# A graph layer with residual and layer norm on one core: more single-row loads on SyncE, and in another order

## The chip, the core and the metric

One core of a Trainium2 chip runs the whole kernel. Its engines are TensorE (PE; PEld is its weight load), VectorE (DVE), ScalarE (ACT), GpSimd (POOL) and SyncE (SP), which only issues transfers. The metric is the device time of one execution in microseconds (us); lower is better.

## What is computed

```python
# x (100000,128) f32; src, dst (25000,) int32, edges sorted by dst
edge_input = concat([x[src], x[dst]])
h = relu(edge_input @ msg_w1 + msg_b1)
messages = segment_sum(h @ msg_w2 + msg_b2, dst, num_segments=100000)
u = relu(concat([x, messages]) @ upd_w1 + upd_b1)
y = x + u @ upd_w2 + upd_b2
out = (y - mean(y)) / sqrt(var(y) + 1e-5)        # row by row
```

Every row of x goes through the update. Only rows that some edge points to get a message, so the kernel updates all 100,000 rows as if they had none, and in addition computes the row anew for each edge and writes that result over the first one.

## The kernel before

The nodes are cut into 49 groups of 2048 (128 partitions x 16 rows), the edges into 49 groups of 512 (4 columns of 128 edges). In step t (0 to 49) PE, ACT and DVE work on node group t and on edge group t-1. Each engine has its own program, written out in order; semaphores tie them together.

- **POOL** fetches the rows that the edges name, with one indirect DMA for 128 of them (line 871): for each edge group g four columns of source rows (`gather_src`) and four of destination rows (`gather_dst`). After them it writes the finished rows of edge group g-6 with four indirect DMAs (`scatter_group`, line 897). The rings `src_x`, `dst_x` and `edge_z` hold 8 groups. The scatter of group g waits until the plain store of node group g+1 has landed (`z_stored`), since the plain store would otherwise overwrite it.
- **SP** runs steps of its own. In step t it loads node group t+3 (`load_x`, line 263, 1 MB, waits until DVE has used the buffer), loads the flags that tell where a destination goes on (`load_same`, line 269, edge group t+2, a broadcast to 128 partitions), fetches some single rows of x (`gather_by_row`), and stores node group t-2 (`store`, line 283, 1 MB, waits for ACT and DVE to have normalised it). `node_x` and `node_z` are rings of 4, so node group t+4 can be written only when the store of group t has landed.
- **Single rows.** For some edge groups the fourth source column is left out by POOL and fetched by SP, row by row, 0.5 KB each: a register load of n row numbers from `list_rows` (line 286, TENSOR_LOAD), and then for each row two small instructions and a DMA (line 290). `BY_ROW` lists these groups: 8, 14, 20, 26, 32 and 38. A column is spread over the six steps in front of its group, 24, 20, 24, 20, 20 and 20 rows (`BY_ROW_STEPS`). In SP's steps 2 to 37 there are thus rows in every step. The last group (48) has a column with 40 edges for source and destination; both go by row in steps 42 to 45 (`BY_ROW_LAST`), 20 rows each.

What a text below calls "store", "load", "flags" and "rows" are SP's lines 283, 263, 269 and 290; "the number load" is line 286.

Of the kernel before, what the change touches and what calls it, by code (L numbers as in the profile page):

```python
# [13 lines left out]
P = 128  # L14
QUAD = 4
# [3 lines left out]
EDGES = W  # L19
NQ = ROWS // QUAD  # L20
RING = 4
AHEAD = 8
# [6 lines left out]

BY_ROW_STEPS = (24, 20, 24, 20, 20, 20)  # L30
BY_ROW_LAST = 42

# [7 lines left out]
def gnn_resnorm(nc, x, src, dst, msg_w1, msg_b1, msg_w2, msg_b2, upd_w1, upd_b1, upd_w2, upd_b2, out):  # L40
# [17 lines left out]
    assert 0 < REST_ROWS <= 2 * BY_ROW_STEPS[1] and sum(BY_ROW_STEPS) == P  # L58
    BY_ROW = [g for g in range(AHEAD, GROUPS - 2 * len(BY_ROW_STEPS) + 2, len(BY_ROW_STEPS))]
    assert BY_ROW[-1] <= BY_ROW_LAST and BY_ROW_LAST + 4 < GROUPS - 1  # L60
# [12 lines left out]
    def has_nodes(t):  # L73
        return 0 <= t < GROUPS
# [21 lines left out]
    with ExitStack() as ctx:  # L96
# [6 lines left out]
        def sems(name, n):  # L103
            return [sem(f"{name}{q}") for q in range(n)]
# [62 lines left out]
        def early(tile, q, n, dt):  # L167
# [24 lines left out]
            sem(n) for n in ("lists_f", "lists_turned", "tables_made", "flags_made"))  # L192
        x_in, z_stored, same_in = sems("x_in", RING), sems("z_stored", RING), sems("same_in", RING)
        all_in, falls_made, falls_max, falls_added, unsorted_made = (
# [26 lines left out]
        def wait(eng, s, value):  # L221
            if value > 0:
                eng.wait_ge(s, value)
# [33 lines left out]
        def _(sp):  # L257
# [7 lines left out]
            def load_same(g):  # L265
                q = g % RING
                wait(sp, sum_done, g - RING + 1)
                row = goes_on[EDGES * g:EDGES * (g + 1)].rearrange("(a w) -> a w", a=1).partition_broadcast(P)
                sp.dma_start(same[:, q, :], row).then_inc(same_in[q], 16)

            def store(t):
                q = t % RING
                sp.wait_ge(act_normed, t + 1)
                sp.wait_ge(dve_normed, t + 1)
                if t == 0:

                    full = (NODES - SHORT) // ROWS
                    for a, b in ((0, full // 8 * 8), (full // 8 * 8, full)):
                        rows = out[a * ROWS:b * ROWS, :].rearrange("(p j) f -> p j f", j=ROWS)
                        sp.dma_start(rows, node_z[a:b, q]).then_inc(z_stored[q], 16)  # L280
                    return
                rows = out[first_node(t):first_node(t) + NODES, :].rearrange("(p j) f -> p j f", j=ROWS)
                sp.dma_start(rows, node_z[:, q]).then_inc(z_stored[q], 16)

            def rows_by_row(to, c, what, first, n, done):
                _, index = nc.values_load_multi_w_load_instructions(
                    list_rows[c % P:c % P + 1, c // P, what, first:first + n], engines=[mybir.EngineType.SP],
                    min_val=0, max_val=N - 1, skip_runtime_bounds_check_because="it is the number of a row of x")
                for p in range(n):
                    sp.dma_start(to[first + p:first + p + 1, :], x[bass.ds(index[p], 1), :]).then_inc(done, 16)  # L290

            def gather_by_row(t):
                for k, g in enumerate(BY_ROW):
                    part = t - (g - len(BY_ROW_STEPS))
                    if 0 <= part < len(BY_ROW_STEPS):
                        if part == 0:

                            sp.wait_ge(turned, turn_place[g - AHEAD + 1, "src"] + 1)
                        rows_by_row(src_x[:, g % AHEAD, QUAD - 1, :], QUAD * g + QUAD - 1, SRC,
                                    sum(BY_ROW_STEPS[:part]), BY_ROW_STEPS[part], src_by_row[k % 2])  # L300
                part, g = t - BY_ROW_LAST, GROUPS - 1
                if 0 <= part < 4:
                    if part == 0:
                        sp.wait_ge(turned, turn_place[g - AHEAD + 1, "src"] + 1)
                    if part == 2:
                        sp.wait_ge(z_done, out_place[g - AHEAD + 1, "edge"] + 1)
                    to, what = (src_x, SRC) if part < 2 else (dst_x, DST)
                    half = REST_ROWS // 2
                    rows_by_row(to[:, g % AHEAD, QUAD - 1, :], COLS - 1, what, part % 2 * half,
                                REST_ROWS - half if part % 2 else half, rest_by_row)  # L310

# [44 lines left out]
            load_same(0)  # L356
            load_same(1)
            load_x(2)
            sp.wait_ge(lists_in, 16 * 6)
            for t in range(STEPS + 2):  # L360
                if has_nodes(t + 3):
                    load_x(t + 3)
                if 2 <= t + 2 < GROUPS:
                    load_same(t + 2)
                gather_by_row(t)
                if has_nodes(t - 2):
                    store(t - 2)
# [280 lines left out]
        def _(dve):  # L648
# [60 lines left out]
            def sum_edges(t):  # L709
                g = t - 1  # L710
                dve.wait_ge(m_done, t)
                dve.wait_ge(same_in[g % RING], 16 * (g // RING + 1))
                wait(dve, sum_done, g)
# [322 lines left out]
```

## Time and profile before

| | us |
|---|---|
| median of 3 runs | 755.3 (754.67 to 757.84) |
| the profiled execution, its own time | 754.14 |
| its span | 752.5 |
| granted TensorE clock, mean over the span | 0.979 of 2.4 GHz |

The time has some 1.6 us around the span. The profile gives for each engine how long it was busy, who waited for whom, and the chain of work that ended last. SP is an issuing engine: its transfers stand in the timeline with the time that the issue took, not the transfer. "issue" as the releaser of a wait is time in which an engine waited for nothing that the profile shows.

### The profile page before, as it was taken

Reading aid. Unit: us, or ns where it says so; the run is one execution under the profiler, and the core shown is the slowest. Engines: PE = TensorE matmul, PEld = TensorE weight load, DVE = VectorE, ACT = ScalarE, POOL = GpSimd, SP = SyncE. Lnnn points to the kernel's source line nnn. Section 1 sums busy time; section 2 is a strip of 40 time slices with the busy share of each in tenths; the row PEclk is TensorE's granted clock in tenths of the full one; section 3 lists DMA queues with packets and bytes.
Section 4 is the critical chain, followed back from the end, with each engine's and each line's share of the span. In section 5 each row is a group of like instructions: output and inputs, shape, how many; then the busy total and the mean of one; then the engine's idle time right before and its main releaser. Section 6 shows DMA issues by size and latency. Waiting matters only on the chain.

```text
span 752.5 us, 17330 instructions
## 1 busy us (share of the span) xinstructions
PE 699.6 (93%) x4521; PEld 581.8 (77%) x4521; DVE 686.9 (91%) x1505; ACT 653.1 (87%) x1429; POOL 568.5 (76%) x591
## 2 busy tenths in 40 slices
PE   2999999999999999999999999999999989799930
PEld 1788888888888888888888888888888878688720
DVE  4799999999999999999999999999999989699940
ACT  1699999999999999999999999999999989699860
POOL 6777677777777777777777777777777777777776
PEclk9999999999999999999999999999999999999975
DMA  6847656655755675575576466566659655554341
GB/s 163 290 132 223 217 174 234 215 178 196 242 192 169 210 234 184 180 250 197 172 247 210 171 217 241 171 212 209 208 175 367 212 188 189 174 177 149 119 159 41
DMA packets 46260, 148.41 MB, mean 197 GB/s; under 512 B 15536, under 2 KB 24274, under 8 KB 33619
## 3 DMA queue, kind: packets, MB, share of 16 engines
q1 hardware_dynamic: 25489, 110.80, 41.8%
q0 software_dynamic: 18560, 36.49, 15.7%
q8 instruction: 37, 0.61, 0.3%
q14 instruction: 62, 0.51, 0.2%
q10 hardware_dynamic: 2112, 0.01, 0.2%
HBM read 84.71 MB, written 64.30 MB: 198 GB/s over the span
## 4 chain that ended last, share of the span: by engine, by line
PE 74%; POOL 15%; issue 7%; DMA 2%; POOLq 1%; DVE 1%; SPq 0%; ACT 0%; ACTq 0%
PE out_ps L438 23%; PE turned_ps L398 14%; POOL out L897 6%; PE pre_ps L406 6%; PE out_ps L425 6%; PE pre_ps L403 5%; PE pre_ps L404 5%; POOL src_x L871 5%; PE edge_ps L457 4%; POOL dst_x L871 4%; PE edge_ps L403 4%; PE edge_ps L406 4%; PE edge_ps L404 4%; DMA dst_x<-in_x,dst_t 1%; DMA list_rows<-dst_pad 1%
## 5 line engine op out<-in xcount | busy, mean ns | idle before, releaser
L568 ACT ACTIVATE node_z<-node_z,shift,scale 128x128 f32<-128x128 f32 x735 | 303.0, 487 | 0.0
L897 POOL DMA_INDIRECT out<-edge_z,out_t x196 | 195.9, 999 | 62.1 <-issue 61.2
L871 POOL DMA_INDIRECT dst_x<-in_x,dst_t x187 | 179.4, 959 | 57.0 <-issue 54.6
L871 POOL DMA_INDIRECT src_x<-in_x,src_t x181 | 176.4, 975 | 55.2 <-issue 50.0
L438 PEld LDWEIGHTS out_ps<-w_out,node_u 128*128 128x128 f32 x1568 | 207.6, 193 | 6.9 <-ACT node_u L550 0.7
L438 PE MATMUL out_ps<-w_out,node_u 128*128 128x128 f32 x1568 | 207.7, 276 | 0.1
L675 DVE BATCH_NORM_STATS2 stats<-node_z 128x6 f32<-128x256 f32 x392 | 149.7, 424 | 1.8
L654 DVE TENSOR_TENSOR node_xT<-turned_ps,node_xT 128x512 fp32r<-128x512 f32 x196 | 134.4, 686 | 9.5 <-ACT node_xT L542 3.3
L670 DVE TENSOR_TENSOR node_z<-out_ps,node_x 128x512 f32<-128x512 f32 x196 | 133.4, 680 | 4.8 <-PE out_ps L438 4.2
L550 ACT ACTIVATE node_u<-pre_ps,b_u 128x512 f32<-128x512 f32 x196 | 133.6, 682 | 3.7 <-PE pre_ps L406 3.3
L542 ACT ACTIVATE node_xT<-turned_ps 128x512 fp32r<-128x512 f32 x196 | 114.8, 586 | 8.1 <-PE turned_ps L398 8.1
L398 PE MATMUL turned_ps<-ident,node_x 128*128 128x128 f32 x784 | 118.1, 274 | 0.0
L403 PE MATMUL pre_ps<-node_xT,upd_parts 128*128 128x512 f32 x196 | 114.1, 582 | 0.0
L398 PEld LDWEIGHTS turned_ps<-ident,node_x 128*128 128x128 f32 x784 | 96.8, 141 | 16.6
L425 PE MATMUL out_ps<-b_parts,ones 128*128 128x512 bf16 x245 | 94.2, 384 | 0.0
L406 PE MATMUL pre_ps<-node_xT,upd_parts 128*128 128x512 f32 x196 | 82.6, 421 | 0.2 <-DVE node_xT L654 0.2
L404 PE MATMUL pre_ps<-node_xT,upd_parts 128*128 128x512 f32 x196 | 77.1, 393 | 0.0
L714 DVE TENSOR_TENSOR_SCAN summed<-same,summed,edge_m 128x512 f32<-128x512 bf16 x48 | 61.0, 1271 | 2.1 <-ACT edge_m L580 2.1
L556 ACT ACTIVATE edge_u<-edge_pre,b_u 128x512 f32<-128x512 f32 x49 | 35.5, 724 | 30.9 <-DVE edge_pre L722 30.9
L695 DVE TENSOR_SCALAR edge_z<-edge_z,scale,shift 128x128 f32<-128x128 f32 x196 | 61.8, 390 | 0.0
L438 PE MATMUL out_ps<-w_out,edge_u 128*128 128x128 f32 x392 | 52.9, 279 | 4.1 <-ACT edge_u L556 4.1
L406 PEld LDWEIGHTS pre_ps<-node_xT,upd_parts 128*128 128x128 f32 x196 | 36.9, 188 | 23.6 <-DVE node_xT L654 17.1
(95 smaller groups left out, 966.6 us busy)
## 6 DMA issues: line engine op xcount, KB each, us to landing
node_x<-in_x SPq DMA_DIRECT2D x49, 1024.0 KB
out<-node_z SPq DMA_DIRECT2D x48, 1024.0 KB, 5.1
src_x<-in_x SPq DMA_DIRECT2D x808, 0.5 KB
same<-goes_on SPq DMA_DIRECT2D x49, 128.0 KB
out<-edge_z,out_t POOLq DMA_INDIRECT x196
dst_x<-in_x,dst_t POOLq DMA_INDIRECT x187
src_x<-in_x,src_t POOLq DMA_INDIRECT x181
out<-node_z SPq DMA_DIRECT2D x1, 832.0 KB
```

The lines of the kernel that those rows point to most:

```text
L398: c = pe.transpose(turned_ps[:, bank, j * P:(j + 1) * P], rows[:, q, first + j, :], ident[:, :])
L403: pe.matmul(to, weight[LOW], xT[:, HIGH, :], start=start, stop=False)
L404: pe.matmul(to, weight[HIGH], xT[:, HIGH, :], start=False, stop=False)
L406: return pe.matmul(to, weight[HIGH], xT[:, LOW, :], start=False, stop=stop)
L425: pe.matmul(out_ps[:, place % 2, :], ones[:, :], b_parts[:, :], start=True, stop=False, skip_group_check=True)
L438: y = pe.matmul(out_ps[:, bank, j * P:(j + 1) * P], u[:, j * P:(j + 1) * P], w_out[:, :], start=False, stop=(j == QUAD - 1), skip_group_ch ...
L550: act.activation(node_u[:, k % 2, :], pre_ps[:, k % 2, :], ACT.Relu, bias=b_u[:, :]).then_inc(u_done, 1)
L568: scaled = act.activation(z, z, ACT.Identity, bias=shift[:, t % 2, b:b + 1], scale=scale[:, t % 2, b:b + 1])
L654: dve.tensor_tensor(to[:, LOW, :], turned_ps[:, place % 2, :], to[:, HIGH, :], ALU.subtract).then_inc(low_made, 1)
L675: s = dve.bn_stats(stats[:, t % 2, b0 + j:b0 + j + 2, :].rearrange("p b s -> p (b s)"), z[:, j:j + 2, :].rearrange("p b f -> p f b"))
L871: pool.indirect_dma_start(to[:, j, :], None, x[:, :], bass.IndirectOffsetOnAxis(ap=index[:, c + j:c + j + 1], axis=0)).then_inc(done, 16)
L897: pool.indirect_dma_start(out[:, :], bass.IndirectOffsetOnAxis(ap=index[:, j:j + 1], axis=0), rows[:, j, :], None, bounds_check=N - 1, oob ...
```

## The change

Four things are edited, all of them in SP's program and in what goes with it:

- A column goes over five steps, 28, 24, 28, 24 and 24 rows. `BY_ROW` becomes 8, 13, 18, 23, 28, 33, 38, 43 (eight columns instead of six), so SP fetches 1024 rows for them instead of 768, in its steps 3 to 42, and POOL has two gathers fewer. The last group's rows move to steps 43 to 46.
- The number load for step t+1 is issued at the end of step t, behind the wait for the normalised node group and ahead of the store. Before, it came behind the store, the load and the flags, right ahead of the rows.
- The flags come for two edge groups with one DMA, in every second step.
- The DMA of a single row has the argument `bounds_check=None`.

```diff
-BY_ROW_STEPS = (24, 20, 24, 20, 20, 20)
-BY_ROW_LAST = 42
+BY_ROW_STEPS = (28, 24, 28, 24, 24)
+BY_ROW_LAST = 43
...
-    BY_ROW = [g for g in range(AHEAD, GROUPS - 2 * len(BY_ROW_STEPS) + 2, len(BY_ROW_STEPS))]
+    BY_ROW = [g for g in range(AHEAD, BY_ROW_LAST + 1, len(BY_ROW_STEPS))]
...
             def load_same(g):
-                q = g % RING
-                wait(sp, sum_done, g - RING + 1)
-                row = goes_on[EDGES * g:EDGES * (g + 1)].rearrange("(a w) -> a w", a=1).partition_broadcast(P)
-                sp.dma_start(same[:, q, :], row).then_inc(same_in[q], 16)
+
+                q, n = g % RING, min(2, GROUPS - g)
+                wait(sp, sum_done, g - RING + 2)
+                row = goes_on[EDGES * g:EDGES * (g + n)].rearrange("(a w) -> a w", a=1).partition_broadcast(P)
+                sp.dma_start(same[:, q:q + n, :].rearrange("p g w -> p (g w)"), row).then_inc(same_in[q // 2], 16)
+
+            def normed(t):
+                sp.wait_ge(act_normed, t + 1)
+                sp.wait_ge(dve_normed, t + 1)
...
-                for p in range(n):
-                    sp.dma_start(to[first + p:first + p + 1, :], x[bass.ds(index[p], 1), :]).then_inc(done, 16)
...
+            def rows_by_row(to, index, first, done):
+                for p, i in enumerate(index):
+                    sp.dma_start(to[first + p:first + p + 1, :], x[bass.ds(i, 1), :], bounds_check=None).then_inc(done, 16)
...
             for t in range(STEPS + 2):
                 if has_nodes(t + 3):
                     load_x(t + 3)
-                if 2 <= t + 2 < GROUPS:
-                    load_same(t + 2)
-                gather_by_row(t)
+                if (t + 1) % 2 == 0 and 2 <= t + 1 < GROUPS:
+                    load_same(t + 1)
+                gather_by_row(rows)
+                if has_nodes(t - 2):
+                    normed(t - 2)
+                rows = numbers_of(t + 1)
                 if has_nodes(t - 2):
                     store(t - 2)
```

`numbers_of(t)` is the number load of step t with the place that its rows go to; `gather_by_row(rows)` waits for the ring at a column's first part, as before, and issues the rows.

SP around its steps 2 and 3, before. `list_rows` holds the row numbers, `node_z` what is stored, `same` the flags:

```order
L280 DMA out<-node_z 104x2048
L280 DMA out<-node_z 2x2048
L263 DMA node_x<-in_x 128x2048
L269 DMA same<-goes_on 128x512
L286 TENSOR_LOAD list_rows
L290 ISA
L290 DMA src_x<-in_x 1x128
```

The same place in the changed program:

```order
L289 TENSOR_LOAD list_rows
L283 DMA out<-node_z 104x2048
L283 DMA out<-node_z 2x2048
L263 DMA node_x<-in_x 128x2048
L270 DMA same<-goes_on 128x1024
L296 ISA
L296 DMA src_x<-in_x 1x128
```

The number load stands ahead of the store, the flags' DMA is twice as wide, and the first row stands directly behind the flags (directly behind the load in the steps without flags). A single row is one fused register instruction and one DMA in both programs.

POOL at edge groups 13 and 14 before (the rows between belong to the scatter of group 7 and to branches that are not taken here):

```order
L871 DMA src_x<-in_x,src_t 128x128 x4
L871 DMA dst_x<-in_x,dst_t 128x128 x4
L902 TENSOR_LOAD far
L918 COMPARE_AND_BRANCH
L897 DMA out<-edge_z,out_t 100000x128 x4
...
L871 DMA src_x<-in_x,src_t 128x128 x3
```

and with the change:

```order
L887 DMA src_x<-in_x,src_t 128x128 x3
L887 DMA dst_x<-in_x,dst_t 128x128 x4
L918 TENSOR_LOAD far
L934 COMPARE_AND_BRANCH
L913 DMA out<-edge_z,out_t 100000x128 x4
...
L887 DMA src_x<-in_x,src_t 128x128 x4
```

The group with three source gathers is now 13 instead of 14. Over the whole program POOL has nine such groups (48 included) instead of seven; all else on POOL, PE, ACT and DVE stands as it stood.

## Rows read from the trace of the kernel before

**Rows 1.** The page: busy time and share of each engine, and the chain by engine.

```profile
PE 699.6 (93%) x4521; PEld 581.8 (77%) x4521; DVE 686.9 (91%) x1505; ACT 653.1 (87%) x1429; POOL 568.5 (76%) x591
...
PE 74%; POOL 15%; issue 7%; DMA 2%; POOLq 1%; DVE 1%; SPq 0%; ACT 0%; ACTq 0%
```

**Rows 2.** Who waited for whom: us in total, times, longest us.

```profile
POOL out L897 <- issue: 61.2, 193, 2.6
POOL dst_x L871 <- issue: 57.0, 187, 0.3
...
PE turned_ps L398 <- DMA dst_x<-in_x,dst_t: 6.3, 4, 3.8
...
DVE node_z L670 <- DMA out<-node_z: 0.5, 1, 0.5
```

**Rows 3.** Timeline of POOL: start, duration in us, what [idle before <-releaser].

```profile
77.43 1.00 POOL L897 DMA_INDIRECT out<-edge_z,out_t  x1 [2.61 <-issue]
...
525.41 0.94 POOL L871 DMA_INDIRECT src_x<-in_x,src_t  x1 [0.30 <-issue]
526.66 0.95 POOL L871 DMA_INDIRECT src_x<-in_x,src_t  x1 [0.30 <-issue]
...
749.24 0.97 POOL L897 DMA_INDIRECT out<-edge_z,out_t  x1 [0.30 <-issue]
```

**Rows 4.** Line 283 (store) between 69 and 71 us: who waited, its landing.

```profile
  POOL out L897: 2.6, 1
...
DMA to landing us min/median/max: 5.9/5.9/5.9
```

**Rows 5.** The chain in order of time: one PE group of steps 36, 37, 46.

```profile
522.86 0.89 PE out_ps L438 x8
536.96 0.89 PE out_ps L438 x8
...
672.43 0.89 PE out_ps L438 x8
```

**Rows 6.** Timeline of SP's issues: start, time to the last one's end, how many.

```profile
62.00 8.14 SPq L290 DMA_DIRECT2D src_x<-in_x  x20
70.23 0.37 SPq L283 DMA_DIRECT2D out<-node_z  x1
...
302.87 0.38 SPq L283 DMA_DIRECT2D out<-node_z  x1
...
303.78 0.68 SPq L269 DMA_DIRECT2D same<-goes_on  x1
308.37 10.12 SPq L290 DMA_DIRECT2D src_x<-in_x  x24
318.59 0.38 SPq L283 DMA_DIRECT2D out<-node_z  x1
```

**Rows 7.** Register loads, ns min/median/max: at 43.7, at 608.7, from 230 on, POOL's.

```profile
L286 SPq TENSOR_LOAD <-list_rows x1: 1633/1633/1633, 43.7 to 43.7; - x1
...
L286 SPq TENSOR_LOAD <-list_rows x1: 1387/1387/1387, 608.7 to 608.7; - x1
...
L286 SPq TENSOR_LOAD <-list_rows x23: 2894/3523/4092, 231.9 to 550.4; - x23
...
L902 POOLq TENSOR_LOAD <-far x9: 286/288/1019, 609.2 to 709.4; - x9
```

**Rows 8.** Timeline of SP: a burst of six, and a load later on.

```profile
563.24 0.37 SPq L283 DMA_DIRECT2D out<-node_z  x1
...
564.14 0.82 SPq L269 DMA_DIRECT2D same<-goes_on  x1
565.06 1.34 SPq L283 DMA_DIRECT2D out<-node_z  x1
...
567.24 0.73 SPq L269 DMA_DIRECT2D same<-goes_on  x1
...
638.24 0.35 SPq L263 DMA_DIRECT2D node_x<-in_x  x1
```

More of the change, by code:

```diff
@@ L192, in gnn_resnorm @@
             sem(n) for n in ("lists_f", "lists_turned", "tables_made", "flags_made"))
-        x_in, z_stored, same_in = sems("x_in", RING), sems("z_stored", RING), sems("same_in", RING)
+        x_in, z_stored, same_in = sems("x_in", RING), sems("z_stored", RING), sems("same_in", RING // 2)
         all_in, falls_made, falls_max, falls_added, unsorted_made = (
@@ L265, in load_same @@
             def load_same(g):
-                q = g % RING
-                wait(sp, sum_done, g - RING + 1)
-                row = goes_on[EDGES * g:EDGES * (g + 1)].rearrange("(a w) -> a w", a=1).partition_broadcast(P)
-                sp.dma_start(same[:, q, :], row).then_inc(same_in[q], 16)
+                q, n = g % RING, min(2, GROUPS - g)
[5 more added lines that the diff above has]
+                sp.wait_ge(dve_normed, t + 1)
             def store(t):
                 q = t % RING
-                sp.wait_ge(act_normed, t + 1)
-                sp.wait_ge(dve_normed, t + 1)
                 if t == 0:
@@ L283, in store, with load_numbers @@
                 sp.dma_start(rows, node_z[:, q]).then_inc(z_stored[q], 16)
-            def rows_by_row(to, c, what, first, n, done):
+            def load_numbers(c, what, first, n):
                 _, index = nc.values_load_multi_w_load_instructions(
@@ L288, in rows_by_row, with numbers_of @@
                     min_val=0, max_val=N - 1, skip_runtime_bounds_check_because="it is the number of a row of x")
-                for p in range(n):
-                    sp.dma_start(to[first + p:first + p + 1, :], x[bass.ds(index[p], 1), :]).then_inc(done, 16)
-            def gather_by_row(t):
+                return index
+            def rows_by_row(to, index, first, done):
+                for p, i in enumerate(index):
+                    sp.dma_start(to[first + p:first + p + 1, :], x[bass.ds(i, 1), :], bounds_check=None).then_inc(done, 16)
+            def numbers_of(t):
                 for k, g in enumerate(BY_ROW):
@@ L295, in gather_by_row @@
                     if 0 <= part < len(BY_ROW_STEPS):
[L296 to L300, printed above, removed]
+                        first = sum(BY_ROW_STEPS[:part])
+                        index = load_numbers(QUAD * g + QUAD - 1, SRC, first, BY_ROW_STEPS[part])
+                        return src_x[:, g % AHEAD, QUAD - 1, :], index, first, src_by_row[k % 2], g if part == 0 else None, "src"
                 part, g = t - BY_ROW_LAST, GROUPS - 1
                 if 0 <= part < 4:
[L303 to L307, printed above, removed]
-                    half = REST_ROWS // 2
-                    rows_by_row(to[:, g % AHEAD, QUAD - 1, :], COLS - 1, what, part % 2 * half,
-                                REST_ROWS - half if part % 2 else half, rest_by_row)
+                    half = REST_ROWS // 2
+                    to, what, name = (src_x, SRC, "src") if part < 2 else (dst_x, DST, "dst")
+                    index = load_numbers(COLS - 1, what, part % 2 * half, REST_ROWS - half if part % 2 else half)
+                    return to[:, g % AHEAD, QUAD - 1, :], index, part % 2 * half, rest_by_row, g if part % 2 == 0 else None, name
+                return None
+            def gather_by_row(rows):
+                if rows is None:
+                    return
+                to, index, first, done, new, name = rows
+                if new is not None and name == "src":
+                    sp.wait_ge(turned, turn_place[new - AHEAD + 1, "src"] + 1)
+                if new is not None and name == "dst":
+                    sp.wait_ge(z_done, out_place[new - AHEAD + 1, "edge"] + 1)
+                rows_by_row(to, index, first, done)
             def lists(name):
@@ L356, in _ @@
             load_same(0)
-            load_same(1)
             load_x(2)
             sp.wait_ge(lists_in, 16 * 6)
+            rows = numbers_of(0)
             for t in range(STEPS + 2):
@@ L711, in sum_edges @@
                 dve.wait_ge(m_done, t)
-                dve.wait_ge(same_in[g % RING], 16 * (g // RING + 1))
+                dve.wait_ge(same_in[g % RING // 2], 16 * (g // RING + 1))
                 wait(dve, sum_done, g)
```

## The prediction, made before the changed kernel ran

> **What bounds the kernel now.** I read the busy shares first. PE has 93% and POOL only 76%, and the chain that ended last is put down to PE for 74% [rows 1]. That looks like a kernel bound by TensorE, and it is not the whole truth. The table of waits says that POOL is idle in front of nearly each of its indirect DMAs, never for another engine but for "issue", 0.3 us at a time, with one wait of 2.6 us [rows 2]. In its timeline a gather starts 1.25 us after the one before, of which 0.94 is busy and 0.30 issue; the last DMA starts at 749.24 of 752.5 us [rows 3]. So POOL works without a pause from its first gather to the end, and its idle share is the fixed price of issuing. The reader should see two clocks side by side. PE makes a step in 536.96 - 522.86 = 14.1 us; from there to 672.43 are nine more steps, which at 14.1 would take 126.9 us and took 135.5, so late in the kernel PE stands about 8.6 us behind its own pace, part of it in four waits for gathered rows, 6.3 us in all [rows 2, 5]. POOL needs twelve DMAs a group, some 15.3 us, with eight groups of lead to eat up. **The end is POOL's**: whatever shortens PE's path alone by a few us changes nothing, and a DMA taken from POOL counts in full.
>
> Only one thing makes POOL wait. Its first scatter starts at 77.43 after 2.61 us of idle time [rows 3], and the store that SP issued at 70.23 lands 5.9 us later, at 76.1, with POOL as the one who waited for it, 2.6 us [rows 4, 6].
>
> SP is the third clock. A step with 24 rows lasted 318.59 - 302.87 = 15.7 us [rows 6]: store, load and flags until 304.46, the number load until the first row at 308.37, rows until 318.49. That is longer than PE's 14.1; steps with 20 rows are shorter. From the store of group 1 at 70.23 to that of group 35 at 563.24 [rows 6, 8] SP took 493.0 us for 34 steps, 14.5 each, where PE took 34 x 14.1 = 479.4: stores came 13.6 us later against their step than at the start. What SP loses shows in the ring of `node_z`: once, DVE waited 0.5 us for a store [rows 2]. SP reaches its limit, but only in the last of these steps.
>
> **The change, part by part.**
>
> *Two gathers fewer on POOL.* 2 x 1.25 = 2.5 us, all of it on the path: **-2.5**.
>
> *The bound.* Before and after, a single row is the same fused register instruction and the same DMA instruction, field for field; the built DMA carries the same operands with and without the argument. A row therefore costs what it did: 24 rows took 10.12 us, 0.42 each [rows 6]. I take **0**. If the argument did save something on SP, 0.05 us a row would be 1.3 us a step, which would be margin and no gain, since POOL is the end.
>
> *The number load.* Alone it cost 1.39 us for 20 numbers and 1.63 for 24 [rows 7], so 0.06 us a number; 28 cost an estimated 1.88. Behind store, load and flags it cost 2.9 to 4.1 us, 3.5 in the median [rows 7]. The reason is visible on another engine: POOL's load of a single value takes 288 ns, but 1019 when it falls 2.3 us behind a store. It is the read that the store's transfer holds up. Ahead of the store it should cost its 1.63 to 1.88 again, about 2 us less a step. It now also stands in front of the store: where SP has waited for the normalised group, the store goes out 1.6 to 1.9 us later.
>
> The Trainium skill, page "DMA: Bandwidth & Descriptors", section "Latency and other measured facts", puts the floor of such a load at about 600 ns. Here the 288 ns decide, and the sum above goes by rows.
>
> *Flags for two groups.* One DMA in every second step; it took 0.68 us there [rows 6] and 0.82 in the burst [rows 8]; half of it with the gap is up to 0.5 us a step on SP. Its wait asks for the same count of sums as before.
>
> *Rows.* 28 cost 11.7 and 24 cost 10.0 us. **SP's step** then has store and load 0.9 (302.87 to 303.78), first register instruction 0.15, waits 0.1, half the flags 0.5, and 11.7 + 1.9 or 10.0 + 1.6: 15.2 with 28 rows, 13.3 with 24. Two and three of them make a mean of **14.05 us, just PE's 14.1**, if nothing holds up the rows. All of this lies beside POOL's work. Its cover is the ring: the 13.6 us that stores could slip before DVE felt it, of which the first store takes 1.3 (below). Another 8.6 us can be lost by PE before POOL is late. Over 40 steps with rows, 12.3 + 8.6 = 20.9 us is **0.5 us a step**. Up to a mean of 14.6 SP costs nothing; each 0.1 us above it costs 4 us.
>
> *The first store.* Step 3 had 20 rows behind a number load and ended with the store at 70.23. Now step 2 has no rows, and step 3 has 28: load and flags as before from 57, rows from 58.0 to 69.8, the number load of 24 (1.63), store at 71.6. POOL's first scatter waits for it, so **+1.3**. Bounds: 0 if the rows run a little faster, +3 if they are held up.
>
> *The store's new neighbours.* Rows are issued right behind store and load. No step of the kernel before does this, so the cost of it is bounded: 0 by the load at 638.24, which was issued 2.2 us behind a store in 0.35 us, and by the register load above, whose delay is that of a read, which a row doesn't do; the other end is the burst behind the store at 563.24. There the third DMA took 0.82, the fourth 1.34, and the last of four 0.73, where a store alone took 0.38 and the late load 0.35 [rows 6, 8]: from 564.14 to 567.97, 3.8 us for four, instead of 1.9 at the 0.45 to 0.5 that store and load took each. If rows fare the same, a step loses 1.4 us beyond the sum. Nearest to a row I take the load at 638.24, since a row is 0.5 KB into one partition and the burst's DMAs go to 128, and put the loss at 0 to 0.5 us. I hold this value least firmly of all.
>
> One rule speaks against the edit as such. In the trace a row costs SP 0.42 us and 128 of them 53 us, against 1.25 us of POOL. The Trainium skill, page "DMA: Bandwidth & Descriptors", section "Rules for kernel authors", advises to coalesce small transfers, as under 64 KB one pays mostly overhead; its fixed cost of about 2 us for each DMA (section "Anatomy of one DMA") would make 28 rows 56 us. The trace disagrees: rows overlap, and 24 took 10.12.
>
> **Sum:** 754.14 - 2.5 + 1.3 = 752.9 us for the profiled execution. The median of the runs shown is 1.2 us above it: **754.1**.
>
> **The rivals.**
>
> *A. Rows behind a store are held up as in the burst.* SP's step becomes 14.05 + 1.4 = 15.45. The ring's slack is gone by about step 13, from there PE waits for stores at SP's pace, and POOL with it. 40 x (15.45 - 14.1) = 54 us, less the 20.9 that are free: +33 at most, and 2.5 us less for POOL's two gathers: about **785**. For it: the third DMA in a row behind a store and a load was slow, 0.68 and 0.82 us [rows 6, 8]. Against it: the 0.35 us at 638.24. It decides from 0.5 us a step on.
>
> *B. A small hold-up,* 0.5 to 0.9 us a step (a few slower rows): 0 to 16 us, so 755 to 771, most likely **760**.
>
> *C. The argument does something after all, or the first store is not later.* Then the gain is the full 2.5 us, 752.8. This is within 0.5% too. For a gain of more than 3.8 us POOL would have to lose three DMAs or become faster in issuing, and I see nothing for that.
>
> *D. The rows of a column land too late.* The last part of a column goes out ahead of the store of the group four steps back, and the ring lets that store be no later than DVE needs it, in the first half of the PE step that turns the rows. Before, columns went the same way, and the table of waits names four waits of PE for POOL's gathers [rows 2] and none for SP's rows. It fails only where A holds too, and then costs no more than A.
>
> **How the numbers follow.** About 0.5% (3.8 us) is what a measurement of this kernel can tell from no change. The forecast (with C) has 0.52, A 0.27, B 0.15; 0.06 is left for causes on the fast side that I don't see. Within 0.5% (751.5 to 759.1) lie the forecast and a few parts of B: 0.54. Slower is 0.40, faster 0.06. Most of what is likely lies in the forecast's own range, 752 to 758. For eight in ten the range must reach over B and most of A: 751.5 to 786.
>
> **What would show it.** In the profile after: POOL still at 1.25 us a gather, its first scatter near 78.7; the number load at 1.6 to 1.9 us in all steps; rows at 0.42 us from the first on; SP's steps at 13.3 and 15.2 us; no waits of DVE for stores. If A holds, the first rows behind a store are 0.7 us or more apart, DVE waits for stores in most steps from about 13 on, and PE's steps are 15 us long. The prediction is wrong if POOL is not the end: if PE's chain carries waits for stores, or if the first scatter is later by more than 3 us.

## The result, and the profile after

| | before | after |
|---|---|---|
| median, us | 756.57 (754.67 to 758.24, 4 runs) | 764.62 (764.27 to 766.68, 4 runs) |
| ratio | | 1.0113, interval 1.0078 to 1.0147 |
| the profiled execution, its span | 754.14, 752.5 | 764.93, 763.3 |

The change makes the kernel 1.1% slower. The forecast was 754.1 us, a little faster than before, with a range of 751.5 to 786.0: the time lies in the range, on the side of rival B, but it moved the other way.

Who waited for whom, after (us in total, times, longest us); VectorE and TensorE:

```profile
DVE node_z L686 <- DMA out<-node_z: 24.7, 21, 2.9
...
PE edge_ps L422 <- DVE src_xT L670: 11.6, 11, 2.1
```

The first row is what matters. VectorE waited for a store once, for 0.5 us, before [rows 2]; now it waits 21 times, 24.7 us in all, and TensorE waits behind it. The ring of stored groups has run dry: all four buffers hold groups whose store is not over. Where that starts is seen in the busy time of each engine, here in two of four stretches:

```profile
core 0: us, PE busy (x) PEld busy (x) DVE busy (x) ACT busy (x) POOL busy (x), PEclk, DMA share, GB/s
100.00:290.00 190.00, 188.85 (x1222) 159.11 (x1244) 185.70 (x405) 178.48 (x393) 144.31 (x148) 1.00 0.60 203
290.00:660.00 370.00, 355.21 (x2212) 288.06 (x2253) 338.20 (x737) 323.66 (x711) 283.52 (x284) 1.00 0.59 196
```

Until 290 us TensorE is busy almost without a gap. In the 370 us from there to 660 it lacks 14.8 us, at the same granted clock of 1.00. Two starts of a step lie in that stretch, those of steps 20 and 44, and behind them that of step 48 (timeline of PE, a turn of node_x opens a step):

```profile
294.89 0.38 PE L414 MATMUL turned_ps<-ident,node_x 128*128 128x128 f32 x2
...
657.70 0.38 PE L414 MATMUL turned_ps<-ident,node_x 128*128 128x128 f32 x2
...
714.26 0.49 PE L414 MATMUL turned_ps<-ident,node_x 128*128 128x128 f32 x3
```

The 24 steps take 362.8 us, 15.1 each instead of 14.1 [rows 5]. They lose 24.4 us together, about what VectorE waited; the idle time of 14.8 shows only a part of that. The pace of 15.1 is SyncE's: its timeline of issues shows where a step goes. The columns are start, time to the end of the last issue, and how many.

```profile
58.44 0.36 SPq L263 DMA_DIRECT2D node_x<-in_x  x1
...
59.49 11.75 SPq L296 DMA_DIRECT2D src_x<-in_x  x28
73.00 0.38 SPq L286 DMA_DIRECT2D out<-node_z  x1
...
357.28 0.38 SPq L286 DMA_DIRECT2D out<-node_z  x1
357.71 0.42 SPq L263 DMA_DIRECT2D node_x<-in_x  x1
358.17 0.91 SPq L270 DMA_DIRECT2D same<-goes_on  x1
359.27 12.46 SPq L296 DMA_DIRECT2D src_x<-in_x  x28
373.57 0.37 SPq L286 DMA_DIRECT2D out<-node_z  x1
373.99 0.42 SPq L263 DMA_DIRECT2D node_x<-in_x  x1
374.60 10.85 SPq L296 DMA_DIRECT2D src_x<-in_x  x24
387.49 0.37 SPq L286 DMA_DIRECT2D out<-node_z  x1
```

From the store at 357.28 to the one at 387.49 two steps take 30.2 us, 15.1 each. From store 1 at 73.00 to store 40, at 659.32, 39 steps take 586.3, 15.03 each; the prediction's sum said 14.05. Where the extra microsecond sits is seen in single rows, taken out of the runs of 24 and of 28 above, the first ones of each:

```profile
374.60 0.72 SPq L296 DMA_DIRECT2D src_x<-in_x  x1
375.51 0.93 SPq L296 DMA_DIRECT2D src_x<-in_x  x1
376.62 0.23 SPq L296 DMA_DIRECT2D src_x<-in_x  x1
...
359.27 1.00 SPq L296 DMA_DIRECT2D src_x<-in_x  x1
360.45 0.28 SPq L296 DMA_DIRECT2D src_x<-in_x  x1
```

A row's issue takes 0.23 us and comes every 0.41 us once the run flows. Of a run that a store opens, the third and the fourth DMA as a rule take 0.7 to 1.0 instead: two rows (0.72, 0.93) in a step without flags, the flags (0.91) and a row (1.00) in a step with them. The load right behind the store is issued in its usual 0.42, and about 3 us behind the store it is over. I call this the **hold**; it costs some 1.2 us a step. Before the change SyncE met it too, in each of its steps with rows between 100 and 560 us: the flags stood third, and the number load behind them paid 2 us. The flags' own row before the change (ns, min/median/max) shows it:

```profile
L269 SPq DMA_DIRECT2D same<-goes_on x32: 677/915/1256, 100.1 to 549.4; - x32
```

The 0.68 us that the prediction read at 303.78 is the shortest of these 32; the median is 0.92, where flags that are not held take 0.45 (at 638.65 before the change, at 368.91 in run 10 below).

The number load did what the prediction said in the median; the longest, 2.13 us, is over its 1.9 (ns, min/median/max):

```profile
L289 SPq TENSOR_LOAD <-list_rows x44: 1382/1698/2131, 51.3 to 695.4; - x44
```

GpSimd no longer works without a pause to the end: behind its DMA at 745.84 it waits for the landing of the last plain store.

```profile
751.03 0.97 POOL L913 DMA_INDIRECT out<-edge_z,out_t  x1 [4.22 <-DMA out<-node_z]
```

### The profile page after: what moved, and what is told of

Same layout as the page of the kernel before. It is cut to its first block and busy times, and to the rows that moved or that the text cites. A ratio compares the mean times of both kernels' runs of the same rounds, so it can differ in the third digit from the quotient of the medians.

```text
span 763.3 us, 17997 instructions
## 1 busy us (share of the span) xinstructions
PE 704.9 (92%) x4440; PEld 580.2 (76%) x4521; DVE 686.1 (90%) x1505; ACT 653.4 (86%) x1429; POOL 572.3 (75%) x589
## 5 line engine op out<-in xcount | busy, mean ns | idle before, releaser
L913 POOL DMA_INDIRECT out<-edge_z,out_t x196 | 201.5, 1028 | 69.6 <-issue 64.7
L887 POOL DMA_INDIRECT src_x<-in_x,src_t x179 | 173.7, 970 | 54.6 <-issue 48.8
L686 DVE TENSOR_TENSOR node_z<-out_ps,node_x 128x512 f32<-128x512 f32 x196 | 133.6, 682 | 28.1 <-DMA out<-node_z 24.7
L591 ACT ACTIVATE edge_h<-edge_ps,b_h 128x512 f32<-128x512 f32 x49 | 33.7, 687 | 35.7 <-PE edge_ps L422 34.9
L441 PE MATMUL out_ps<-b_parts,ones 128*128 128x512 bf16 x164 | 63.2, 385 | 0.0
```

Of the source, the lines that this page charges most:

```text
L686: dve.tensor_tensor(z, out_ps[:, place % 2, :].rearrange("p (j f) -> p j f", j=QUAD), rows, ALU.add).then_inc(z_done, 1)
L887: pool.indirect_dma_start(to[:, j, :], None, x[:, :], bass.IndirectOffsetOnAxis(ap=index[:, c + j:c + j + 1], axis=0)).then_inc(done, 16)
L913: pool.indirect_dma_start(out[:, :], bass.IndirectOffsetOnAxis(ap=index[:, j:j + 1], axis=0), rows[:, j, :], None, bounds_check=N - 1, oob ...
```

## The experiments

The theory after reading the two traces: with 25.6 rows a step and the hold, SyncE's step is 15.0 us, over TensorE's 14.1; the ring of four gives out at about step 20 and TensorE goes at SyncE's pace. The rivals: the new order of SyncE's program costs something by itself; the ring alone is at fault; the argument made rows slower; the hold belongs to one kind of DMA or one queue. Each ratio below is against the kernel before, run beside the experiment; its median was 755.1 to 756.2 us there.

**1. The changed kernel with the old plan of columns.**

```diff
-BY_ROW_STEPS = (28, 24, 28, 24, 24)
-BY_ROW_LAST = 43
+BY_ROW_STEPS = (24, 20, 24, 20, 20, 20)
+BY_ROW_LAST = 42
...
-    BY_ROW = [g for g in range(AHEAD, BY_ROW_LAST + 1, len(BY_ROW_STEPS))]
+    BY_ROW = [g for g in range(AHEAD, GROUPS - 2 * len(BY_ROW_STEPS) + 2, len(BY_ROW_STEPS))]
```

> The changed kernel with the old column plan: six steps with 24, 20, 24, 20, 20, 20 rows, six columns, last group from step 42. Number load ahead of the store and flags for two groups stay. Theory (SP's pace): SP's mean step falls from 15.05 to about 13.1 us (3.7 rows a step fewer at 0.42, and a number load shorter by 0.2), under PE's 14.1, so DVE does not wait for stores any more and PE is late only for POOL's gathers, as before the change. POOL has its 580 DMAs again. Time within 2 us of the kernel before, 754 to 758. Rival (the new order itself, or flags in pairs, costs the 8 us): the time stays at 762 or more.

Measured: 753.96 us, ratio 0.9968 (0.9948 to 0.9988). The loss comes with the plan of columns; the order, the flags and the argument together make the kernel a little faster than it was. The timeline of SyncE shows why the hold does no harm here:

```profile
351.15 0.37 SPq L286 DMA_DIRECT2D out<-node_z  x1
354.19 0.36 SPq L263 DMA_DIRECT2D node_x<-in_x  x1
354.74 8.46 SPq L296 DMA_DIRECT2D src_x<-in_x  x20
```

Behind the store SyncE is early and waits 3 us until it may load. By then the hold is over, and 20 rows take 8.46 us, 0.42 each. Where it waits for less, part of the hold is left: with the load 1.91 us behind the store at 394.61, the flags still take 0.71. Over the steps it is some 0.2 us instead of 1.3, and SyncE has the time. A SyncE with time to spare hardly sees the hold; one without time pays it in each step. With this plan VectorE waits for no store, and GpSimd's wait ahead of its first scatter shrinks from 2.61 [rows 3] to 1.23 us (timeline of POOL):

```profile
76.93 1.00 POOL L913 DMA_INDIRECT out<-edge_z,out_t  x1 [1.23 <-issue]
```

**2. The number load back behind the store.**

```diff
-            rows = numbers_of(0)
...
-                gather_by_row(rows)
+                gather_by_row(numbers_of(t))
...
-                rows = numbers_of(t + 1)
```

> The changed kernel with the number load back in its old place, behind store, load and flags, ahead of the rows. Theory: the load of 24 to 28 numbers is held up by the store's transfer (some 2 us) in place of the rows (some 1.1 us), so SP's mean step goes from 15.05 to about 16.1 us, and as SP already sets the pace, 40 steps cost about 40 us: near 800. Rival (what is held up is SP as such, for a time counted from the store, whatever comes next): the number load would hide in the hold as well as the rows do, the step stays at 15.1 and the time at 764.

Measured: 813.16 us, ratio 1.0765 (1.0723 to 1.0806). With the same plan, moving the number load ahead of the store is worth 48 us. The load's own row (ns, min/median/max):

```profile
L289 SPq TENSOR_LOAD <-list_rows x44: 1651/3774/4611, 58.8 to 746.6; - x44
```

The median is 3.77 us instead of 1.70, 2.1 more a step. Stores 1 to 40 come every 16.22 us instead of 15.03, 1.2 more, so the rows pay some 0.9 less of the hold. The pace is near the 16.1 expected; the time is 13 us above the expected 800; 39 steps of 1.2 us more make 46 of the 48.

**3. Without the argument.**

```diff
-                    sp.dma_start(to[first + p:first + p + 1, :], x[bass.ds(i, 1), :], bounds_check=None).then_inc(done, 16)
+                    sp.dma_start(to[first + p:first + p + 1, :], x[bass.ds(i, 1), :]).then_inc(done, 16)
```

> The changed kernel without the argument bounds_check=None at the single rows. Theory: the two programs hold the same instructions with the same fields, so the time is that of the changed kernel, 764 to 766, and a row still takes 0.41 us. Rival (the argument does save time on SP): rows would take longer here, and each 0.02 us a row would cost about 0.5 us a step and 20 us in all.

Measured: 763.16 us (762.15 to 766.04), ratio 1.0107 (1.007 to 1.0144), beside 1.0113 for the change: no difference.

**4. A ring of five stored groups.**

```diff
+Z_RING = 5
...
-        node_z = sb("node_z", [P, RING, ROWS, P])
+        node_z = sb("node_z", [P, Z_RING, ROWS, P])
```

(and the same in each index and wait of `node_z` and `z_stored`)

> The changed kernel with a ring of five buffers for node_z instead of four, nothing else. Theory (PE is late because DVE waits for a free node_z buffer, which SP's late stores free): a fifth buffer gives 14 us more slack, which SP's loss of 0.95 us a step uses up only near the last step with rows; DVE's waits for stores fall from 24.7 us to under 5, and the time falls to POOL's end, 752 to 757. The load of x (27 us ahead) may become the next wait. Rival (PE is late for the transfers of rows or for contention of data): the ring changes nothing, 764.

Measured: 759.88 us, ratio 1.0056 (1.0036 to 1.0077): half of the loss is left, and the expected 752 to 757 was missed. The first step of the expectation came true, since no wait of VectorE for a store is in the table. What took its place (waits of TensorE, then one of them in its timeline, and a stretch behind it):

```profile
PE turned_ps L415 <- issue: 14.0, 5, 5.7
...
433.97 1.09 PE L415 MATMUL turned_ps<-ident,src_x 128*128 128x128 f32 x4 [4.81 <-issue]
...
433.90:438.50 4.60, 4.53 (x17) 3.85 (x18) 1.66 (x4) 2.46 (x5) 3.57 (x4) 0.50 0.82 259
```

This is the turn of group 28; the longest wait, 5.71 us at 584.54, is that of group 38. Both have a column by row. SyncE's own timeline has the last rows of group 28:

```profile
421.56 10.39 SPq L297 DMA_DIRECT2D src_x<-in_x  x24
434.06 0.38 SPq L287 DMA_DIRECT2D out<-node_z  x1
```

They are issued until 431.95, and TensorE turns them at 433.97. The profile names no releaser for these waits; that it is the rows is read from this order in time. A long wait also costs more than it lasts: the granted clock was 1.00 from 423 to 429 us (2.4 GHz) and 0.50 (1.2 GHz) behind the wait of 4.81, from 433.9 to 438.5, and the step of group 28's turn took 21.8 us, 7.7 more than 14.1 (422.78 to 444.59). In the changed kernel TensorE's waits of up to 2.1 us left the clock at 1.00. SyncE's stores 1 to 40 still come at 15.04 us a step; a deeper ring only lets it fall further behind, until the next thing that it delivers is late. This is rival D of the prediction, met once the ring no longer hides it. So the pace is the cause, and the ring the place where it showed first.

**5. The load behind the rows.**

```diff
-                if has_nodes(t + 3):
-                    load_x(t + 3)
                 if (t + 1) % 2 == 0 and 2 <= t + 1 < GROUPS:
                     load_same(t + 1)
                 gather_by_row(rows)
+                if has_nodes(t + 3):
+                    load_x(t + 3)
```

> The changed kernel with one edit: the 1 MB load of node_x stands behind the single rows of its step, not right behind the store. It tells which transfers are held. After the store at 373.57 of the changed kernel came the load (0.43 us), then rows of 0.72 and 0.93 us, then rows of 0.41 us: the third and fourth transfer in line are slow. Theory S, whatever stands third and fourth behind a store of 1 MB is held: the rows are now second to fourth, the hold stays, SyncE's step stays at 15.0 us and the time at 763 to 767. Rival L, it takes two transfers of 1 MB in a row: the hold of some 1.0 us a step goes, the step is 14.0 to 14.2 us, less than TensorE's, and the time is 750 to 755. Under both the loads start some 10 us later in their step, which costs nothing as long as they are issued more than 10 us ahead of their use; they stood 39 us ahead.

Measured: 769.92 us, ratio 1.0179 (1.0151 to 1.0206). Rival L falls: a store alone is enough. Theory S was right that the hold stays, and 3 us too low in its time; SyncE's step is 15.13 us, and 24 rows behind a store take 11.44 us where they took 10.85. The timeline, then single rows out of those 24:

```profile
374.49 0.37 SPq L286 DMA_DIRECT2D out<-node_z  x1
375.05 11.44 SPq L296 DMA_DIRECT2D src_x<-in_x  x24
...
375.95 1.26 SPq L296 DMA_DIRECT2D src_x<-in_x  x1
377.40 0.89 SPq L296 DMA_DIRECT2D src_x<-in_x  x1
```

The held ones are the third and the fourth row here, the fourth and the fifth DMA counted from the store, and they are over 3.8 us behind it. So the place in line alone does not decide: the hold falls on what is issued between some 1 and 3 to 4 us behind the store, from the third DMA on.

**6. Flags for one group a step again.**

```diff
-                if (t + 1) % 2 == 0 and 2 <= t + 1 < GROUPS:
-                    load_same(t + 1)
+                if 2 <= t + 2 < GROUPS:
+                    load_same(t + 2)
```

(with the one-group `load_same` and its four semaphores of the kernel before)

> The changed kernel with one part undone: flags come for one group in each step again, so one transfer more in every second step. The sum took 0.5 us a step for this part, from flags that took 0.7 to 0.9 us behind a store. Theory: the transfer behind store and load costs 0.7 to 0.9 us in each step that has one, but the rows behind it are then held for less, so the step grows by 0.15 to 0.45 us, and over 40 steps in which SyncE is the limit the time grows by 6 to 18 us: 771 to 783. Rival: the hold is a fixed sum of time that the next transfers share, whatever they are, so a flags transfer costs no more than its ordinary 0.4 us in 20 steps out of 40, which is 8 us at most: 765 to 773, and the row behind the flags shows less than the 0.997 us it has in the changed kernel's paired steps.

Measured: 776.18 us, ratio 1.0258 (1.0226 to 1.0291), in the theory's range. Stores 1 to 40 now come every 15.32 us instead of 15.03, and 39 x 0.29 is 11.3 of the 11.6 us. Where SyncE is the limit, one DMA of some 0.6 us in every second step is worth more than 11 us. The rival's row isn't there: the row behind the flags takes 0.97 us in the median, where it took 1.01 (34 and 17 steps between 100 and 620 us).

**7. Seven columns, one group later.**

```diff
-    BY_ROW = [g for g in range(AHEAD, BY_ROW_LAST + 1, len(BY_ROW_STEPS))]
+    BY_ROW = [g for g in range(AHEAD + 1, BY_ROW_LAST - 3, len(BY_ROW_STEPS))]
```

> The changed kernel with the columns of single rows starting one group later (group 9 instead of 8), seven of them instead of eight; five steps for each as before. SyncE's step 3, in front of store 1, then carries no rows, so store 1 leaves some 6 to 8 us earlier, and 35 steps instead of 40 carry 25.6 rows on average. By the account of the changed kernel (40 steps by 0.94 us over TensorE's 14.1, less 21 us of slack, is 17 us, and TensorE's last step began 17.3 us later) this gives 35 x 0.94 - 21 - 7 = 5 us later for TensorE, inside the 6.5 us by which GpSimd ends after it, and GpSimd has one gather fewer than in the kernel before (1.25 us) and loses its wait for store 1 (2.6 us): 751 to 756. Rival, the time at which store 1 leaves has nothing to do with the slack: TensorE is 12 us later and the time 757 to 761.

Measured: 760.8 us, ratio 1.006 (1.0037 to 1.0083). The expectation missed; the rival's time is the measured one. Store 1 left at 67.55 instead of 73.00, but store 4 at 117.96, where the changed kernel had it at 117.33: a load waits until VectorE has used its buffer, 4.9 us for the next one, so SyncE can't use an early start. What stays is five steps with rows fewer, 5 x 0.94 = 4.7 us, and TensorE's last step began 4.3 us earlier (709.98 and 714.26).

**8. ScalarE issues the stores.**

```diff
-                if has_nodes(t - 2):
-                    normed(t - 2)
                 rows = numbers_of(t + 1)
-                if has_nodes(t - 2):
-                    store(t - 2)
...
                 if nodes:
                     copy_turned(t, 0)
+                if has_nodes(t - 3):
+                    store(t - 3)
...
+            store(GROUPS - 2)
             edge_relu(GROUPS)
             normalise(GROUPS - 1, ACT_RUNS[2])
             normalise(GROUPS - 1, ACT_RUNS[3], last=True)
+            store(GROUPS - 1)
```

(`normed` and `store` move into ScalarE's program, `act` in place of `sp`)

> The changed kernel with its stores issued by ScalarE's queue, in front of the relu of the edges' update in the following step, where ScalarE waits 0.64 us a step for VectorE (31.4 us in 49 waits); SyncE keeps loads, flags, number loads and all single rows of the five-step columns. It tells whether the hold is in the queue or in what the store's data occupies. Theory Q, the hold is of SyncE's own queue, behind a store that stands in it: the third and fourth transfers of a step take their ordinary 0.41 us, SyncE's step falls by 0.43 us for the store and 1.2 to 1.3 us for the hold to 13.3 us and it waits in every step; the time is then GpSimd's or TensorE's end: 750 to 755, with the waits of VectorE for a store gone. Rival E, the data of the store holds up whatever is issued in those 3 us, from any queue: rows of 0.7 to 1.2 us then stand in the middle of a run of rows, SyncE's step is 14.4 to 14.6 us and the time 752 to 758. Rival A, the store costs ScalarE more than it idles there and TensorE waits for that, by 0.2 to 0.4 us a step: 758 to 772.

Measured: 751.0 us, ratio 0.9934 (0.9912 to 0.9955): faster than both kernels. Rival A falls: TensorE's steps stay at 14.1 us, and ScalarE's relu behind the store still waits 0.62 us for VectorE. The store in ScalarE's timeline, and single rows of SyncE's in the four microseconds behind it:

```profile
365.61 0.35 ACTq L604 DMA_DIRECT2D out<-node_z  x1
```

```profile
365.71 0.37 SPq L263 DMA_DIRECT2D node_x<-in_x  x1
...
366.71 0.34 SPq L280 DMA_DIRECT2D src_x<-in_x  x1
367.24 1.47 SPq L280 DMA_DIRECT2D src_x<-in_x  x1
368.89 0.83 SPq L280 DMA_DIRECT2D src_x<-in_x  x1
369.90 0.23 SPq L280 DMA_DIRECT2D src_x<-in_x  x1
```

Theory Q falls, rival E holds in kind: SyncE's rows are held (1.47 and 0.83 us) by a store that stands in another engine's queue, over the steps some 1.1 us each. The time is 1 us below E's range. The Trainium skill, page "DMA: Bandwidth & Descriptors", section "Issuing engines are not separate DMA queues", says that transfers of all issuers run on the same 16 engines and that issuing from several saves only the time to initiate them; the held rows agree with the first of the two. SyncE itself is still slower than TensorE:

```profile
204.09 0.37 SPq L263 DMA_DIRECT2D node_x<-in_x  x1
...
441.80 0.37 SPq L263 DMA_DIRECT2D node_x<-in_x  x1
```

These are the loads of groups 16 and 32, 14.86 us a step apart, above E's 14.4 to 14.6. But only loads, flags and rows fall behind with it now, and in the steps with rows a load still stands at least 19 us ahead of TensorE's step on it; the stores, which had the least slack, keep ScalarE's and so TensorE's pace, and the ring of stored groups never runs dry. TensorE waits twice, 2.0 us in all, at turns of groups with a column by row (38 and 43), so this plan is near its own limit too.

**9. The same, with the first two stores a step earlier.**

```diff
-                if has_nodes(t - 3):
+                if has_nodes(t - 3) and t - 3 > 1:
                     store(t - 3)
...
                     normalise(t - 2, ACT_RUNS[3], last=True)
+                    if t - 2 <= 1:
+                        store(t - 2)
```

> As the kernel with ScalarE's stores, and the first two stores go in the step before, right behind the last normalisation of their group, so that store 1 leaves at 64 to 66 us instead of 70 (73.0 in the changed kernel, 70.2 in the kernel before), and GpSimd's first scatter no longer waits for it. If ScalarE's stores bring SyncE out of the way, the end is GpSimd's: 749.2 us in the kernel before, less two gathers (2.5) and this wait (2.6), so 744, and then TensorE's own end (its last step at 697 and 49 behind it, 746) comes first: 748 to 752. Rival: it makes no difference of over 1 us against the kernel with ScalarE's stores, since TensorE's end already came last there.

Measured: 750.76 us, ratio 0.9942 (0.992 to 0.9963). The rival's number holds: no difference of over 1 us in the medians. Its reason doesn't: in both traces the last work is GpSimd's, not TensorE's. In run 8 GpSimd's first scatter no longer waited (it starts at 75.80 after the usual 0.30 us), so the expected 2.6 us were not there to win. In the single traces the first scatter starts 1.0 us earlier here and the last DMA 1.1 us.

**10. Stores with an eighth of their bytes.**

```diff
-                rows = out[first_node(t):first_node(t) + NODES, :].rearrange("(p j) f -> p j f", j=ROWS)
-                sp.dma_start(rows, node_z[:, q]).then_inc(z_stored[q], 16)
+                rows = out[first_node(t):first_node(t) + NODES, :].rearrange("(p j) f -> p j f", j=ROWS)[:, 0:2, :]
+                sp.dma_start(rows, node_z[:, q, 0:2, :]).then_inc(z_stored[q], 16)
```

> The changed kernel with stores that write 2 of each partition's 16 rows (128 KB instead of 1 MB, from the same 128 partitions; store 0 is whole), so most of the output is not written: it measures what the store's bytes do to the transfers behind it. So far the hold followed the store: it fell on rows when the load was moved away, on rows in the middle of a run when ScalarE issued the store, and on nothing where SyncE waited 2 to 4 us behind the store. Theory D, it is the time that the store's bytes keep the transfer engines busy: with an eighth of them, the third and fourth transfer behind the store take 0.41 to 0.5 us, SyncE's step is 13.6 to 13.9 us, under TensorE's 14.1, no wait of VectorE for a store is left, and the time is 750 to 754. Rival I, it comes from issuing a store for 128 partitions and a load behind it, whatever the bytes: the hold of 1.2 us a step and the time of 762 to 766 stay.

Measured: 750.16 us, ratio 0.9941 (0.992 to 0.9962), with most of the output left unwritten. SyncE's timeline:

```profile
355.18 0.37 SPq L286 DMA_DIRECT2D out<-node_z  x1
355.60 0.43 SPq L263 DMA_DIRECT2D node_x<-in_x  x1
356.22 9.74 SPq L296 DMA_DIRECT2D src_x<-in_x  x24
368.00 0.37 SPq L286 DMA_DIRECT2D out<-node_z  x1
368.43 0.43 SPq L263 DMA_DIRECT2D node_x<-in_x  x1
368.91 0.45 SPq L270 DMA_DIRECT2D same<-goes_on  x1
369.54 11.69 SPq L296 DMA_DIRECT2D src_x<-in_x  x28
383.13 0.38 SPq L286 DMA_DIRECT2D out<-node_z  x1
```

The store has the same partitions, the same place and the same number of packets. The queue of all these DMAs, packets, MB and share of the 16 transfer engines, in the changed kernel and in this one:

```profile
q1 hardware_dynamic: 22545, 110.93, 41.8%
...
q1 hardware_dynamic: 22545, 66.89, 27.1%
```

In the steps shown 24 rows take 9.74 instead of 10.85 us, the flags 0.45 instead of 0.91, and two steps 27.95 instead of 30.2. Stores 16 to 40 come every 13.98 us, near the forecast's 14.05 and a little over theory D's 13.6 to 13.9, and with that the time is even below the forecast. So most of the hold is the store's bytes. It is not quite gone: in 12 of the 36 steps between 100 and 600 us the DMAs behind the store still take 0.3 to 1.3 us more than usual together, where all 33 of the changed kernel lose 0.87 or more. Whether the bytes are felt in the transfer engines or in the memories was not parted.

**11. ScalarE's stores with the old plan of columns.** The edit of run 1 on top of that of run 8.

> The kernel with ScalarE's stores and the six-step columns of the kernel before (24, 20, 24, 20, 20, 20; six of them). It splits the 4.7 us by which ScalarE's stores with five-step columns beat the kernel before. Theory P: GpSimd's end decides, so the two gathers come back (2.5 us) and the new order's earlier first scatter stays: 752.5 to 754.5, that is the same as the changed kernel with six-step columns (754.0). Rival: the stores' place itself brings the gain, and the time stays at 750 to 751.5.

Measured: 752.85 us (752.13 to 755.9), ratio 0.9973 (0.9956 to 0.999), the same as run 1 (0.9968) and slower than run 8 (0.9934), as theory P had it. ScalarE's stores bring nothing by themselves; they make room for two columns more, which bring GpSimd's two gathers: 752.85 - 751.0 = 1.9 us, or 2.9 by the two ratios, where 2.5 were expected. GpSimd's last DMA starts at 749.82 here and at 746.60 in run 8.

## Why the prediction was wrong, point by point

- **GpSimd is the end, and a gather less counts in full: right for the kernel before, as far as it was tried.** Wherever SyncE is out of the way, taking the two gathers away pays (runs 8 and 11, 1.9 us where the sum had 2.5). In the changed kernel the end is no longer GpSimd's, which the prediction named as the thing that would make it wrong.
- **The argument: right,** 0 (run 3).
- **The number load: right in the median.** 1.70 us, 1.6 to 1.9 forecast; run 2 shows what it saves.
- **Flags: right as a price of SyncE's.** Half a microsecond a step was taken; in run 10, without the hold, a flags DMA and its gap take 0.63 us in every second step, and in run 6 the 20 flags more cost 0.29 a step. So part of the 0.5 was already hold.
- **The first store: too low.** 73.00 instead of the forecast 71.6, a miss of 1.4 us. The step that it ends began at 58.44 where the sum had 57. GpSimd's first scatter starts at 79.36 instead of 78.7.
- **The store's new neighbours: this is the step that failed.** The prediction took 0 to 0.5 us, by the load at 638.24, and held 1.4 us, by the burst [rows 8], for the other end. The hold is 1.2 us a step (24 rows: 10.85 with the store's bytes, 9.74 with an eighth of them), of which 0.2 was in the sum with the flags. The mistake was to choose the nearest row by its kind, and not by its place and time behind the store: the load at 638.24 was the second DMA counted from its store, 2.2 us behind it. A second one is not held as a rule, 0.42 us right behind the store and 0.36 at 1.1 to 3.8 us behind it in run 1, so its 0.35 said nothing of the third and fourth; and the flags behind it, at 638.65, came when the hold was all but over. The third DMA was in front of the prediction in each step, with the flags' 0.92 in the median. In the burst the third and the fourth DMA, counted from the store at 563.24, had 0.82 and 1.34, the very positions that are slow after the change. A row of 0.5 KB is held like a DMA of 128 partitions.
- **The slack, 0.5 us a step: too small.** 40 steps at 15.03 - 14.1 make 37.2 us. TensorE's last step began at 714.26 instead of 696.92, 17.3 later, so 19.9 were absorbed, near the 20.9 forecast. But the end came only 10.8 later (spans 763.3 and 752.5): behind that start there were 55.6 us before and 49.0 after, since before the change the rest was GpSimd's backlog. These 6.5 us of slack at the end come on top of the 8.6 that the sum had, of which 6.3 were TensorE's own waits for gathers before the change [rows 2]; the table after it has none. By the prediction's rule, 4 us for each 0.1 over 14.6, a step of 15.03 would have given 771; it gave 764.6.
- **The rivals.** The mechanism was rival A's: held rows 0.7 us and more apart, waits of VectorE for stores, TensorE's steps at 15.1 us. Its size lay between the two: SyncE's step was 0.98 us above the sum, over B's 0.9 and under A's 1.4, and the time fell in B's 755 to 771. The waits began at step 20 instead of 13; the excess over TensorE was 0.93 us a step, not 1.35. Rival D was real and hidden behind the ring (run 4).
- The rule of the Trainium skill, page "DMA: Bandwidth & Descriptors", section "Rules for kernel authors", that small transfers should be coalesced, would have kept one from the change. The fixed 2 us for each DMA that the prediction set beside it are stated, in the section that it names, for DMAs that GpSimd issues, most of them as the wait until the data has landed; they are no price of SyncE's issue, of which one comes every 0.41 us in a run of rows. 28 rows take 11.69 us in run 10, and in run 8 the change's 256 rows more pay.

## What to carry to other kernels

An issuing engine has a pace of its own, and what follows a large store belongs in it. In this kernel what stood within some 3 us behind a 1 MB store, from the third DMA on, had a held price; elsewhere, look in the trace for DMAs at the same place and distance behind a store, not for DMAs of the same kind, and take the median of all of them, not one. Idle time of the issuing engine right behind the store hides the effect, so the price shows only once the plan has no idle time left. A deeper ring halved the loss and did not cure a pace that is too slow; here it was of more use to move the transfer with the least slack, the store, out of the slow engine's program to one that waits in each step anyway.

## What the runs showed of the hardware

- The issue of a DMA is held when the bytes of a 1 MB store are under way: the third and fourth of the run that it opens take 0.7 to 1.0 us instead of 0.23 (a row) or 0.45 (flags), in all 1.2 us, until some 3 us behind the store (after); with rows alone behind it, the fourth and fifth, 1.26 and 0.89 us, until 3.8 (run 5). With 128 KB from the same partitions, in as many packets, it is gone in 24 of 36 steps and smaller in most others (run 10). It does not matter whether the held DMA has 0.5 KB or goes to 128 partitions.
- It crosses queues: a store issued by ScalarE holds SyncE's rows (0.83 and 1.47 us, run 8).
- A load of 1 MB alone didn't hold the rows behind it (runs 1 and 8, rows at 0.42 us). Why a store does and a load doesn't was not tried.
- A register load by SyncE behind a store takes 3.77 us in the median, ahead of it 1.70 (runs 2 and after), with the same 20 to 28 numbers.
- TensorE's granted clock stayed at 1.00 through waits of up to 2.1 us (after, 290 to 660 us) and was 0.50 for 4.6 us behind a wait of 4.81 us (run 4).
